# A transformer layer on eight cores: the router's softmax and top-8 selection computed for all sixteen token tiles at once

### What does this kernel compute?

```python
# attention over the 128x128 feature pairs of each token; 32 query heads, one key and value
q = einsum('bsD,Ddh->bsdh', x, Wq) + bq;  k, v = x @ Wk + bk, x @ Wv + bv
p = softmax(einsum('bsdh,bse->bsde', q, k) / sqrt(128));  o = einsum('bsde,bse->bsd', p, v)
# the einsum of the scores sums q over its heads h
x = layernorm(x + broadcast(o))
# ffn with a routed low-rank part
base   = x @ base_W.T + base_b
probs  = softmax(x @ router_W.T + router_b)        # 15 entries
topk_p, topk_i = top_k(probs, 8)
w      = einsum('btk,btke->bte', topk_p, onehot(expert_map[topk_i], 8))
h      = einsum('btd,erd->bter', x, A)             # 8 experts, rank 16
x = layernorm(x + base + 2.0 * einsum('bter,eor->bto', h * w, B))
```

### What does the change do?

The sixteen passes of the router's chain become one: the logits of all tiles are transposed into one PSUM bank (128 x 240), one maximum, one sum, one reciprocal and one product serve all tiles, and the ranks come from two comparisons of 128 x 8 x 15 x 15 elements, each followed by a sum over the last axis, in place of 240 comparisons of 15 elements that accumulated. The exponentials stay sixteen instructions. The transposes of the weights go through two banks, and the matmuls that map them to experts and spread them over 128 partitions are 512 columns wide. Two other edits: the staging tiles for wq go from three to two, and the first layer norm writes its result over its input pre1, where it had a tile x1r of its own. The extra debug outputs are off. The last barrier's guard of ScalarE names another semaphore.

```diff
-        wqst = [p0.enter_context(nc.sbuf_tensor(f"wqst{i}", [128, D], BF16)) for i in range(3)]
+        wqst = [p0.enter_context(nc.sbuf_tensor(f"wqst{i}", [128, D], BF16)) for i in range(2)]
...
-                        if c >= 3:
-                            g.wait_ge(s_wqr.h, c - 2)
-                        ds_wq.issue(g, wqst[c % 3][:], wq_d[c * 128:(c + 1) * 128, :])
+                        if c >= 2:
+                            g.wait_ge(s_wqr.h, c - 1)
+                        ds_wq.issue(g, wqst[c % 2][:], wq_d[c * 128:(c + 1) * 128, :])
...
-        x1r = pa.enter_context(nc.sbuf_tensor("x1r", [128, D], BF16))
...
-                                             x1r[:, c * 128:(c + 1) * 128], id128[:],
+                                             pre1[:, c * 128:(c + 1) * 128], id128[:],
...
-                    s_nm.inc(v.tensor_scalar(out=x1r[:], in0=pre1[:], scalar1=rstd[:],
+                    s_nm.inc(v.tensor_scalar(out=pre1[:], in0=pre1[:], scalar1=rstd[:],
                                              scalar2=nmr[:], op0=ALU.mult, op1=ALU.add))
...
+        mbuf = b0.enter_context(nc.sbuf_tensor("mbuf", [128, 1800], BF16))
...
@@ -624,24 +630,42 @@
                                          xT3[:, c, q * 512:(q + 1) * 512],
                                          start=(c == 0), stop=(c == NCH - 1))
                 s_b0m.inc(last)
-                for t in range(TILES):
-                    t_.wait_ge(s_b0e.h, 3)
-                    t_.wait_ge(s_pr.h, 1)
-                    if t >= 1:
-                        t_.wait_ge(s_wce.h, t)
-                    s_lgt.inc(t_.matmul(pC[:, 256:271], lgb[:, t * 128:(t + 1) * 128],
-                                        id15[:], start=True, stop=True))
-                    t_.wait_ge(s_pr.h, 1 + 2 * t + 2)
-                    s_wct.inc(t_.matmul(pC[0:15, 272:400], wcb[:], id128[:],
+                t_.wait_ge(s_b0e.h, 3)
+                last = None
+                for t in range(TILES):
+                    last = t_.matmul(pC[:, 256 + 15 * t:271 + 15 * t],
+                                     lgb[:, t * 128:(t + 1) * 128], id15[:],
+                                     start=True, stop=True)
+                s_lgt.inc(last)
+                t_.wait_ge(s_pr.h, 2)
+                for t in range(TILES):
+                    pq = pC if t % 2 == 0 else pD
+                    if t >= 2:
+                        t_.wait_ge(s_wce.h, t - 1)
+                    s_wct.inc(t_.matmul(pq[0:15, 0:128],
+                                        wcb_a[:, 15 * t:15 * t + 15], id128[:],
                                         start=True, stop=True))
-                    t_.wait_ge(s_wce.h, t + 1)
-                    if t >= 1:
-                        t_.wait_ge(s_hw.h, t)
-                    s_w8.inc(t_.matmul(pD[0:8, 256:384], ohb[:], wctb[:],
-                                       start=True, stop=True))
-                    t_.wait_ge(s_w8e.h, t + 1)
-                    s_w128.inc(t_.matmul(pD[:, 384:512], r16[:], w8b[:],
-                                         start=True, stop=True))
+                t_.wait_ge(s_wce.h, TILES)
+                t_.wait_ge(s_pr.h, 1)
+                for half in range(2):
+                    pq = pE if half == 0 else pF
+                    last = None
+                    for qq in range(2):
+                        last = t_.matmul(pq[0:8, qq * 512:(qq + 1) * 512], ohb[:],
+                                         wctb_a[:, half * 1024 + qq * 512:
+                                                half * 1024 + (qq + 1) * 512],
+                                         start=True, stop=True)
+                    s_w8.inc(last)
+                for half in range(2):
+                    pq = pE if half == 0 else pF
+                    t_.wait_ge(s_w8e.h, half + 1)
+                    last = None
+                    for qq in range(2):
+                        last = t_.matmul(pq[:, qq * 512:(qq + 1) * 512], r16[:],
+                                         w8b_a[0:8, half * 1024 + qq * 512:
+                                               half * 1024 + (qq + 1) * 512],
+                                         start=True, stop=True)
+                    s_w128.inc(last)
 
             @blk.scalar
             def _(s):
@@ -656,68 +680,90 @@
                     ins = s.activation(lgb[:, q * 512:(q + 1) * 512], pq[0:15, 0:512],
                                        AF.Identity, bias=rbc[:])
                 s_b0e.inc(ins, 2)
-                for t in range(TILES):
-                    s.wait_ge(s_pr.h, 1 + 2 * t + 1)
-                    if t >= 1:
-                        s.wait_ge(s_pr.h, 1 + 2 * (t - 1) + 2)
-                    s_exr.inc(s.activation(erow[:], pC[:, 256:271], AF.Exp, bias=nmx[:]))
+                s.wait_ge(s_rmx.h, 1)
+                ins = None
+                for t in range(TILES):
+                    ins = s.activation(erow_a[:, 15 * t:15 * t + 15],
+                                       pC[:, 256 + 15 * t:271 + 15 * t], AF.Exp,
+                                       bias=nmx_a[:, t:t + 1])
+                s_exr.inc(ins)
+                for t in range(TILES):
+                    pq = pC if t % 2 == 0 else pD
                     s.wait_ge(s_wct.h, t + 1)
-                    s_wce.inc(s.activation(wctb[:], pC[0:15, 272:400], AF.Copy))
-                    s.wait_ge(s_w8.h, t + 1)
-                    s_w8e.inc(s.activation(w8b[:], pD[0:8, 256:384], AF.Copy, scale=2.0))
+                    s_wce.inc(s.activation(wctb_a[:, t * 128:(t + 1) * 128],
+                                           pq[0:15, 0:128], AF.Copy))
+                for half in range(2):
+                    pq = pE if half == 0 else pF
+                    s.wait_ge(s_w8.h, half + 1)
+                    s_w8e.inc(s.activation(w8b_a[0:8, half * 1024:(half + 1) * 1024],
+                                           pq[0:8, 0:1024], AF.Copy, scale=2.0))
 
             @blk.vector
             def _(v):
                 v.wait_ge(s_cl.h, 128)
                 vst(v, v.tensor_copy(emf[:], emc[:]))
                 vwt(v)
-                vst(v, v.tensor_scalar(out=selm[0:15, 0:8], in0=iota[:], scalar1=emf[:],
-                                       scalar2=0.0, op0=ALU.is_equal, op1=ALU.add))
+                vst(v, v.tensor_scalar(out=selm_a[0:15, 0:8], in0=iota[:], scalar1=emf[:],
+                                       scalar2=None, op0=ALU.is_equal))
                 vwt(v)
-                s_pr.inc(v.tensor_copy(ohb[:], selm[0:15, 0:8]))
-                for t in range(TILES):
-                    v.wait_ge(s_lgt.h, t + 1)
-                    if t >= 1:
-                        v.wait_ge(s_exr.h, t)
-                    s_pr.inc(v.reduce_max(nmx[:], pC[:, 256:271], axis=AX.X,
-                                          negate=True))
-                    v.wait_ge(s_exr.h, t + 1)
-                    vst(v, v.reduce_sum(sme[:], erow[:], axis=AX.X))
+                s_pr.inc(v.tensor_copy(ohb[:], selm_a[0:15, 0:8]))
+                v.wait_ge(s_lgt.h, 1)
+                s_rmx.inc(v.reduce_max(
+                    nmx_a[:], pC[:, 256:496].rearrange("p (t j) -> p t j", t=TILES),
+                    axis=AX.X, negate=True))
+                v.wait_ge(s_exr.h, 1)
+                e3 = erow_a[:].rearrange("p (t j) -> p t j", t=TILES)
+                vst(v, v.reduce_sum(sme_a[:], e3, axis=AX.X))
+                vwt(v)
+                vst(v, v.reciprocal(rcp_a[:], sme_a[:]))
+                vwt(v)
+                vst(v, v.tensor_tensor(
+                    prob_a[:].rearrange("p (t j) -> p t j", t=TILES), e3,
+                    rcp_a[:].unsqueeze(2).broadcast_to([128, 16, 15]), ALU.mult))
+                vwt(v)
+                for hh in range(2):
+                    p3h = prob_a[:, hh * 120:(hh + 1) * 120].rearrange(
+                        "p (t j) -> p t j", t=8)
+                    vst(v, v.tensor_tensor(
+                        mbuf[:].rearrange("p (t j k) -> p t j k", t=8, j=15),
+                        p3h.unsqueeze(2).broadcast_to([128, 8, 15, 15]),
+                        p3h.unsqueeze(3).broadcast_to([128, 8, 15, 15]),
+                        ALU.is_gt))
                     vwt(v)
-                    vst(v, v.reciprocal(rcp[:], sme[:]))
+                    vst(v, v.reduce_sum(
+                        rank_a[:, hh * 120:(hh + 1) * 120].rearrange(
+                            "p (t j) -> p t j", t=8),
+                        mbuf[:].rearrange("p (t j k) -> p t j k", t=8, j=15),
+                        axis=AX.X))
                     vwt(v)
-                    vst(v, v.tensor_scalar(out=prob[:], in0=erow[:], scalar1=rcp[:],
-                                           scalar2=None, op0=ALU.mult))
-                    vwt(v)
-                    for j in range(15):
-                        ins = v.tensor_scalar(out=sj[:, 15 * j:15 * j + 15], in0=prob[:],
```

(67 more changed lines are left out.)

### What did one profiled run look like?

The page is one execution under the profiler, slowest core; times in us unless marked ns, Lnnn a source line. Parts: engine busy times, 40 slices in busy tenths (PEclk is TensorE's granted clock), DMA queues, the critical chain, the costliest instruction groups (busy, mean ns, idle before and its releaser), DMA issues. The chain is left out here.

```text
span 2580.4 us, 39550 instructions; the slowest of 8 cores (2573.5 to 2580.4 us)
## 1 busy us (share of the span) xinstructions
PE 1760.8 (68%) x15840; PEld 1386.5 (54%) x15840; DVE 659.0 (26%) x1365; ACT 467.6 (18%) x748; POOL 100.2 (4%) x143
## 2 busy tenths in 40 slices
PE   0212247677676677654517999999999999996431
PEld 0111135555555555442206888888888888885321
DVE  1455512234224323442251111111111111112222
ACT  0212123332332333220111000000000000000000
POOL 1000000000000000001000000000000000000000
PEclk9975566556556655657758999999999999998765
DMA  9999910000000000007200333333333333333655
GB/s 108 173 173 172 172 37 4 5 4 3 4 4 4 3 3 5 3 2 76 25 1 11 50 50 50 50 50 50 50 50 50 50 50 50 50 50 134 230 217 224
DMA packets 141869, 161.08 MB, mean 62 GB/s; under 512 B 28794, under 2 KB 129146, under 8 KB 129146
## 3 DMA queue, kind: packets, MB, share of 16 engines
q0 software_dynamic: 90816, 89.27, 25.3%
q1 hardware_dynamic: 46266, 35.72, 4.6%
q10 hardware_dynamic: 4608, 33.56, 3.2%
HBM read 195.35 MB, written 51.38 MB: 96 GB/s over the span
## 5 line engine op out<-in xcount | busy, mean ns | idle before, releaser
L758 PE MATMUL pA<-slab,xT 128*128 128x256 bf16 x4096 | 484.2, 278 | 52.2 <-ACT outb L784 50.8
L758 PE MATMUL pB<-slab,xT 128*128 128x256 bf16 x4096 | 482.9, 278 | 52.3 <-ACT outb L784 52.3
L758 PEld LDWEIGHTS pA<-slab,xT 128*128 128x128 bf16 x4096 | 397.6, 100 | 119.0 <-issue 53.3
L758 PEld LDWEIGHTS pB<-slab,xT 128*128 128x128 bf16 x4096 | 397.1, 99 | 118.3 <-issue 53.4
L804 DVE BATCH_NORM_STATS2 bnf<-outb 128x6 f32<-128x256 bf16 x256 | 109.4, 427 | 890.9 <-ACT outb L784 890.9
L257 PE MATMUL pE<-id,xrows 128*128 128x128 bf16 x256 | 32.4, 306 | 264.2 <-DMA xrows<-x 256.3
L371 PE MATMUL pE<-qf 1*128 1x128 bf16 x1024 | 122.7, 290 | 113.8 <-DMA qf<-scr_qk 112.0
L239 DVE TENSOR_REDUCE wqcol<-wqst 128x128 f32<-128x4096 bf16 x32 | 141.4, 4420 | 169.9 <-DMA wqst<-wq 169.9
L257 PEld LDWEIGHTS pE<-id,xrows 128*128 128x128 bf16 x256 | 24.8, 138 | 271.3 <-issue 271.3
L468 ACT ACTIVATE pbuf<-pE 128x1024 bf16<-128x1024 f32 x128 | 131.4, 1026 | 176.2 <-PE pE L371 169.5
L371 PEld LDWEIGHTS pE<-qf 1*128 1x128 bf16 x1024 | 92.0, 128 | 118.6 <-issue 116.7
(11 more groups left out here) (129 smaller groups left out, 1411.0 us busy)
## 6 DMA issues: line engine op xcount, KB each, us to landing
wqst<-wq POOLq DMA_DIRECT2D x32, 1024.0 KB, 24.3
slab<-wt POOLq DMA_DIRECT2D x64, 512.0 KB, 8.8
y<-our ACTq DMA_DIRECT2D x32, 1024.0 KB, 4.9
xrows<-x POOLq DMA_DIRECT2D x16, 1024.0 KB, 24.5
pre<-outb SPq DMA_DIRECT2D x256, 64.0 KB, 1.6
pre<-pre SPq DMA_DIRECT2D x16, 1024.0 KB, 5.0
wqkv<-wk POOLq DMA_DIRECT2D x1, 1024.0 KB, 17.2
wqkv<-wv POOLq DMA_DIRECT2D x1, 1024.0 KB, 28.6
```

Of the source, the lines that this page charges most:

```text
L758: t_.matmul(pq[:, 0:SLABW], xT3[:, c, t * 128:(t + 1) * 128], sl3[:, c, :], start=(c == 0), stop=False)
```

### What were the times without the change?

| what | us |
|---|---|
| time, median of 3 runs | 2584.53 (2583.37 to 2586.12) |
| the profiled execution: time | 2581.92 |
| the profiled execution: span of the slowest core | 2580.4 |
| spans of the eight cores | 2573.5 to 2580.4 |
| TensorE matmuls busy | 1760.8 (68%) |
| VectorE busy | 659.0 (26%) |
| ScalarE busy | 467.6 (18%) |

### What happened to the run time?

Faster: a run takes 3.1% less time than it did.

The kernel after takes 2502.89 us (median of 8 runs, 2499.24 to 2507.29) against 2583.95 us of the kernel before (8 runs): a ratio of 0.9686, 95% interval 0.9676 to 0.9697, 81.1 us less. The prediction said 2501. Kernel times in this document are medians over executions in which no die of the chip was in its slower state, in which its cores show a lower granted clock.

What follows compares the result with a forecast made beforehand. The prediction took the stretch from router logits to base matmuls as bound by latency, not by any engine's rate. Its sum was 2584.5 - 84.5 + 1 = 2501 us, range 2492 to 2512.

Steps and rivals of the forecast that it cites:

- the stage is bound by latency, all of it on the path: Router's logits to base matmuls: a chain of small operations, no engine's rate, holds TensorE almost idle for 113.5 us.
- The sum of the new stage: Router's chain run once, from logit transposes to start of base matmuls: 29 us instead of 113.5, a gain of 84.5.
- the rate that the prediction names: Two comparisons and two reductions of 1800 elements, priced at 1.08 ns per element of a 4096-element reduction: 8.2 us.
- The first stage would lose 1 us: First stage, wq loads: two staging tiles delay a load until the reduction two chunks back is done, costing 1 us.
- two loads in flight, 12 us of work: First stage: two of three loads per 18.03 us period stay in flight, 12 us against 4.7 of reduction and copy.
- The way it could have ended slower: First stage: DMA engines run dry, each of 32 wq loads exposes over 2.8 us; about 2590 us, slower 0.02.
- The layer norm in place brings no wait: First layer norm: writing it in place removes a buffer and adds no wait.

### Why was the prediction right?

The main cause is shown: the chain of short operations that hops between TensorE, ScalarE and VectorE lay ahead of the base matmuls in TensorE's order, 7.02 us a tile, and is now passed once. The kernel takes 2502.89 us where 2501 were forecast and 2583.95 measured before. The router's stage, from the first logit transpose to the first base matmul, went from 113.2 to 28.2 us (mean of the cores). Parts of the change made alone divide the 85.0 us: replacing only the fifteen accumulating comparisons of a tile by one comparison and one sum, in the old sixteen passes, shortened the stage by 23.2 us; making only the single pass, with the 240 comparisons kept, by 57.2 us. Both together give 4.6 us more than the sum, since the wide form gains more in one pass (36.25 us of comparisons become 8.54) than in sixteen (sixteen times 2.44 become sixteen times 1.0).

- **That the stage is bound by latency, all of it on the path.** The path is right: the base matmuls behind the stage kept their 1148.7 us, from the first to the last tile in one bank, on the mean of the cores, so what the stage lost the kernel lost. Latency is right with one addition. VectorE was busy 59.2 of the 113.5 us, not at any rate of elements but with instructions of 15 elements that last 0.16 to 0.23 us each, and the stage had 46.6 us of this work less afterwards.
- **The sum of the new stage, 29 us; 28.25 measured.** Term by term, from the timeline: the two wide comparisons and two wide sums 8.54 us (forecast 8.2, of which the rate that the prediction names gives 7.8, so the rest must be gaps that it doesn't mention), sum, reciprocal and product before them 1.37 (1.3), mask and weights 0.95 (0.7), the sixteen transposes and their evictions through two banks 6.45 (6.5), the wide matmuls 4.2 (4). The logit transposes and the maximum took 1.43 us where 2.6 was set, and the exponentials 2.86 where 4.5 was: sixteen independent instructions of one engine follow each other faster than each lasts. From the last small matmul to the first base matmul it took 2.5 us and not 1, because VectorE's last wide product with h, 1.2 us, stands there and the sum has no term for it. That those misses, 2.8 us down and 1.5 up with some 0.8 of smaller ones, leave the sum within 1 us is partly luck.
- **Forecasting an operation from its size.** The rate of the 4096-element reduction, 1.08 ns an element, came near at 1800 elements (1.94 us by it, 2.03 measured) and not at 240 (0.26 by it, 0.41 measured): 4.42 us for 4096 and 2.03 for 1800 make 1.04 ns an element and a fixed 0.16 us, which gives the 0.41 for 240 too. The Trainium skill, "VectorE: DVE Perf Modes", section "The TRN2 errata — SBUF-src ops pay a fixed extra latency per instruction", gives a float32 tensor_tensor (N + 151) / 0.96 ns; this agrees with the trace, 2.03 us by it for 1800 and 0.41 for 240 against the same measured. By the same section many small tiles pay the fixed part each time; here the comparison of 225 elements takes 0.40 us, so sixteen of them 6.4 us, against 4.1 for the two of 1800.
- **The first stage would lose 1 us: the term that was mis-sized.** With two staging tiles for wq in place of three the stages ahead of the router lost 4.9 us on the mean of the cores. The step that failed was that two loads in flight, 12 us of work, are enough against 4.7 us of reduction and copy. They keep the DMA engines busy by the trace (share 1.01 to 1.02 with either), yet the engines move less: 166.9 against 170.8 GB/s, mean of the cores on one chip. On core 2 of that chip 5826 packets fill 101.4% of the 16 engines' time between 64 and 320 us with two tiles, and 5985 fill 101.8% with three, so a packet took 0.713 us in place of 0.697. Put back alone, the third staging tile brought 5.5 us (2506.86 against 2512.38 us), and the first stage's reductions spanned 284.6 us instead of 290.1. So the change would have brought some 5 us more without that edit. Why a packet takes longer is open.
- **The way it could have ended slower**, each of 32 wq loads exposing 2.8 us, did not come: the period of two loads grew by 1.04 us on the slowest core. The 5.5 us are 0.17 us for each of the 32 loads.
- **The layer norm in place brings no wait.** Right, by traces, though it was not tried alone. Two runs on one chip, both with three staging tiles, differ in it, in the router's stage and in a guard of the last barrier: one has the old layer norm with only the comparisons changed, the other is the kernel after with the third tile back. From the last reduction of wq to the router's stage they take 926.4 and 926.5 us, mean of the cores, and their times, 2569.06 and 2507.22 us, are 61.8 us apart, as their router's stages are (90.0 and 28.2 us).

### What carries over to other kernels?

Where one tile's chain of tiny operations stands in the order of the engine that has the large work behind it, count the passes, not only that engine's busy time: the sixteen passes held TensorE for 113 us, of which its four small matmuls a tile were 15.4. Pass the chain once for all tiles, wide, and price each new operation from measured ones of the same kind at two sizes, so that the fixed part shows; the pass and the instruction count are two gains, and each can be measured alone. A staging tile given up in a DMA-bound stage is to be priced by the bytes moved per second with and without it, not by whether the queue ever runs empty: here it cost 5.5 us, and the whole change brought 81.1.

### What did the runs show of the hardware?

- Sixteen independent ScalarE exponentials of 128x15 took 2.75 us together: each lasts 0.32 us, and one starts every 0.16. In the serial form one lasts 0.27 us. The accumulating comparisons of VectorE start every 0.15 us and last 0.226.
- Between engines most hops of the chain take 0.08 to 0.15 us from the end of one operation to the start of the next. A few take more: from the last weight eviction on ScalarE to the wide matmul it is 0.26 us (1288.22 to 1288.48), and from the end of the wide maximum on VectorE to the first exponential on ScalarE 0.37 us (1267.94 to 1268.31).
- The first base matmul starts 0.93 us after VectorE's last product ends (1294.20 to 1295.13 us), and 0.98 us before the change (1371.92 to 1372.90). The last product lasts 1.2 us in its wide form and 0.29 in the small one. That TensorE waits there for VectorE's end was read from the two timelines, and not tried.
- A DMA share of 1.01 to 1.02 with two and with three staging tiles hides a difference of 2.3% in the rate (166.9 against 170.8 GB/s); the GB/s column shows it.
